# One-hot tables for a TensorE row selection: VectorE's compares read their operand from a PSUM bank in place of SBUF

## The chip, the cores and the metric

The kernel runs on one core of one Trainium2 chip. The metric is the device time of one execution in microseconds. Before the change it is 7756.27 us, the median of three runs (7755.05 to 7759.39).

## What is computed

A graph network on 12,500 nodes with 16 features and 412,500 edges sorted by destination (the reference, cut):

```
w = relu(edgefeats @ fnet_w1 + fnet_b1) @ fnet_w2 + fnet_b2      # per edge, 13 -> 32 -> 16*16
W = w.reshape(-1, nc, nc)
for _ in range(NREPEATS):                                        # NREPEATS = 2
    xj = hx[edge_src]                                            # one row of 16 per edge
    m = jnp.einsum('ei,eio->eo', xj, W)
    agg = jax.ops.segment_sum(m, edge_dst, num_segments=n_nodes)
    agg = agg * inv_deg[:, None]
    hx = _gru_cell(agg, hx, gru_w_ih, gru_w_hh, gru_b_ih, gru_b_hh)
...
x = _layernorm(x + hx)
x = _layernorm(x + L1(x))          # L1: segment_sum of twice gathered rows, over the same edges
```

The step that matters here is `hx[edge_src]` in the second repeat: for each of 412,500 edges the row of its source node has to be fetched.

## The kernel before, in words

Edges go in tiles of 128, eight tiles make an octet (1,024 edges; there are 403), sixteen octets a block (26 blocks, numbered 0 to 25). The program walks the octets twice, once per repeat (`r`), and then runs the GRU cell on all nodes. Between the repeats the table `hx_tab` is written out. All engines run their own instruction list and meet by semaphores alone; `hold(eng, sem, value)` is a wait. Within an octet the order on each engine is fixed by `block_of` of that engine.

In the first repeat, each of the eight tiles of an octet gets its rows by an indirect DMA issued by POOL (`gather`, L881) into one of `RING` = 8 slots of `xg`. In the second repeat, in blocks 2 to 24, POOL gathers six tiles of each octet only, and the other two are **selected on TensorE**. This goes in groups of two octets, so of four tiles or 512 edges; there are 23 x 8 = 184 groups. The node number of an edge is cut in two: bits 7 to 9 ("mid") and the rest ("low"). For a group:

- `cut_bits` (VectorE, L1715 and L1716) makes `low_bits` and `mid_bits` out of the 512 source numbers, as int32 in SBUF.
- `node_hots` (VectorE, L1726) makes nine of the thirteen one-hot tables `node_hot[g]` (128 x 512, bf16): `low_bits` compared with a number per partition. Five are made in part 0, four in part 1. ScalarE makes the other four from `low_bits` in two steps (`act_hots`, L1293 and L1298).
- `row_sums` (TensorE, L1056) multiplies the tables with the node table split in three bf16 parts: 21 matmuls of 512 columns in part 0 (at even octets), 18 in part 1 (at odd octets).
- `mask_rows` (VectorE, L1733) keeps the rows of the right `mid_bits`, `row_folds` (TensorE, L1066) folds them, and `place_rows` (ScalarE, L1279) puts them into `xg`.

The rows of an octet, however they came, are then spread by `spread_rows` (VectorE, L1688, 128 x 1024 elements, with a table that `place_hots`, L1675, has put into a bank) into `xo`, which TensorE's `edge_sums` (L1035 and L1039) needs before anything else of its octet.

On VectorE, an octet's order is: `spread_rows` of this octet; `place_hots` for the next; at odd octets `cut_bits` and part 0 of `node_hots` for a group ahead; at even octets `mask_rows` and part 1 of `node_hots`; then now and then the work for a window of eight octets (`row_hots`, L1742 and L1745, at octets 0 and 8 of a block; `slot_sums`, L1754; `window_out`, L1762). On TensorE it is: `edge_sums`; at even octets part 0 of `row_sums`, at odd ones `row_folds` and part 1; at octet 6 of a block two transposes (L962, L963) of the next block's edge numbers, which ScalarE copies out (L1222, L1223) and for which VectorE's `place_hots` at octet 7 waits; at octets 1 and 9 `window_sums` (L1081), at 3 and 11 `window_merge` (L1095).

The waits of `cut_bits`, which is where the diff begins: it starts when TensorE is through with part 0 of the group before.

```
hold(dve, src_all_in[par], 16 * (pair + 1))
hold(dve, node_hot_used, XG * n + HALF)
hold(dve, rows_masked, n + 1)
```

PSUM has eight banks. In the second repeat banks 0 and 1 take `edge_sums`, 2 and 3 `row_sums`, 6 the windows, 7 transposes and the placed table; banks 4 and 5 take the counting matmuls (`count_octet`), which in the second repeat run in blocks 0 and 1, three octets of the latter at most.

Of the kernel before, what the change touches and what calls it, by code (L numbers as in the profile page):

```python
# [25 lines left out]
I32 = mybir.dt.int32  # L26
# [46 lines left out]
GE = 2 * TP * P  # L73
# [9 lines left out]
LOW = ~(7 * P) & 16383  # L83
# [17 lines left out]
def program(nc, x, src, dst, ef, w1, b1, w2, b2, wih, whh, bih, bhh, out):  # L101
    with ExitStack() as ctx:
        def sb(name, shape, dt=F32):
            return ctx.enter_context(nc.sbuf_tensor(name, shape, dt))
# [4 lines left out]
        def hold(eng, s, value):  # L109

            eng.wait_ge(s, value)
            eng.nop(nofuse=True)
# [139 lines left out]
        node_hot = arena[:, 18560:21888].bitcast(BF16).rearrange("p (g e) -> p g e", g=XG)[:, :, 0:GE]  # L252
        src_all = arena[:, 21888:22912].bitcast(I32).rearrange("p (a e) -> p a e", a=2)[:, :, 0:GE]
        low_bits = arena[:, 22912:23424].bitcast(I32)[:, 0:GE]
# [4 lines left out]
        node_no = sb("node_no", [P, XG])  # L259
# [3 lines left out]
        fold = sb("fold", [P, NC])  # L263

        bank = [ctx.enter_context(nc.psum_tensor(f"bank{k}", [P, 512], F32)) for k in range(8)]


        g_eft = sb("g_eft", [FD, P])
# [1116 lines left out]
        def _(dve):  # L1385
# [263 lines left out]
            for r in range(REPEATS):  # L1649
# [56 lines left out]
                def cut_bits(n, par, pair):  # L1706
# [4 lines that stand above are left out]
                    if not (isinstance(n, int) and n == 0):  # L1711
                        hold(dve, node_hot_done, DHOT * n)
                    if not (isinstance(n, int) and n == 0):
                        hold(dve, hot_apart, AH * 2 * n)
                    dve.tensor_scalar(low_bits[:, :], src_all[:, par, :], LOW, None, ALU.bitwise_and)  # L1715
                    dve.tensor_scalar(mid_bits[:, par, :], src_all[:, par, :], 7, 7, ALU.logical_shift_right,  # L1716
                                      ALU.bitwise_and).then_inc(bits_cut, 1)
                    dve.wait_ge(bits_cut, n + 3)

                def node_hots(n, part):  # L1720

                    gs = DGS[part]
                    if part == 1:
                        hold(dve, node_hot_used, XG * n + XG)
                    for g in gs:
                        ins = dve.tensor_scalar(node_hot[:, g, :], low_bits[:, :], node_no[:, g:g + 1], None, ALU.is_equal  # L1726
                                                ).then_inc(node_hot_done, 1)

                def mask_rows(n, par):
# [35 lines left out]
                def block_of(b, par, i):  # L1765
# [3 lines left out]
                    for o in range(octets_in(b)):  # L1769
# [17 lines left out]
                        if o % 2 == 1 and group_of(r, b, o, 7) is not None:  # L1787
                            cut_bits(group_of(r, b, o, 7), (o + 7) // 2 % 2,
                                     (b + (o + 7) // OPB - B0) * (BG // 2) + (o + 7) % OPB // 4)
                            node_hots(group_of(r, b, o, 7), 0)  # L1790
                        if o % 2 == 0 and group_of(r, b, o, 4) is not None:
                            mask_rows(group_of(r, b, o, 4), (o + 4) // 2 % 2)
                        if o % 2 == 0 and group_of(r, b, o, 6) is not None:
                            node_hots(group_of(r, b, o, 6), 1)
# [213 lines left out]
```

## Time and profile before

| | |
|---|---|
| median of 3 runs | 7756.27 us |
| the profiled execution | 7747.38 us, its span 7745.6 us |
| granted TensorE clock, mean of the span | 0.726 |
| busy, of the span: TensorE, its weight loads | 74%, 48% |
| VectorE, ScalarE, POOL | 48%, 42%, 73% |

A span is the time from the first to the last instruction. Each digit of a slice is a fortieth of it: the first repeat fills slices 1 to 23, the second 24 to 39. Matmuls are pipelined and their ends modelled, so that a row of a timeline may begin a little before the row ahead of it ends. The same holds on VectorE, where an instruction's record overlaps with the next by some 0.08 us: the distance between starts is what one costs in a row of them.

### The profile page before, as it was taken

To read this page: it belongs to the slowest core of one execution; us is meant where nothing else is said; L and a number is where in the kernel's file an instruction comes from. 1 tells how busy PE (TensorE), PEld (TensorE's weight loads), DVE (VectorE), ACT (ScalarE), POOL (GpSimd) and SP (SyncE) were. 2 spreads that over 40 slices of the span, in tenths; PEclk is the share of its full clock that TensorE was granted. 3 is DMA by queue.
4 is the path that set the end of the run, shared out by engine and by line. 5 is a ranking of instruction groups with operands and counts; after the bars stand their busy time and mean duration, and the time that the engine had idled before them with its cause. 6 is when DMAs were issued, how large, how long until landed. Compare 5 with 4: busy or idle time off the path is not lost.

```text
span 7745.6 us, 166222 instructions
## 1 busy us (share of the span) xinstructions
PE 5717.6 (74%) x46247; PEld 3719.4 (48%) x46247; DVE 3740.8 (48%) x10287; ACT 3259.5 (42%) x7565; POOL 5621.4 (73%) x5778
## 2 busy tenths in 40 slices
PE   2566666666666666666665469999999999999975
PEld 1444444444444444444444245555555555555555
DVE  2444444444444444444444435555555555555533
ACT  0455555555555555455553423333333333333321
POOL 5777777777777777777773777777777777777760
PEclk9666565666665666666666668988889888899875
DMA  5222222222222222222221212222222222222221
GB/s 57 32 38 38 38 36 38 38 38 36 38 37 39 36 37 38 37 37 38 37 38 29 45 34 43 44 43 42 45 42 44 43 43 42 43 42 45 42 53 41
DMA packets 1078668, 310.94 MB, mean 40 GB/s; under 512 B 821596, under 2 KB 1076180, under 8 KB 1076689
## 3 DMA queue, kind: packets, MB, share of 16 engines
q1 hardware_dynamic: 893991, 252.31, 16.5%
q0 software_dynamic: 183744, 47.27, 8.5%
q8 instruction: 455, 7.45, 0.4%
q14 instruction: 478, 3.92, 0.2%
HBM read 193.74 MB, written 105.78 MB: 39 GB/s over the span
## 4 chain that ended last, share of the span: by engine, by line
POOL 48%; PE 22%; issue 18%; DVE 6%; DMA 2%; SPq 1%; DVEq 1%; ACT 0%; POOLq 0%; ACTq 0%
POOL xg L881 48%; PE bank L990 5%; PE bank L1056 5%; PE bank L1081 3%; PE bank L1039 2%; DVE arena L1688 2%; DVE hot_phi L1626 2%; PE bank L1095 1%; PE bank L1197 1%; PE bank L1035 1%; DVE fresh L1641 1%; PE bank L1066 1%; DMA xg<-in_x,src_c 1%; DMA arena<-agg 0%; DMA hist<-zeros 0%
## 5 line engine op out<-in xcount | busy, mean ns | idle before, releaser
L881 POOL DMA_INDIRECT xg<-in_x,src_c x3224 | 3085.6, 957 | 1001.3 <-issue 974.0
L881 POOL DMA_INDIRECT xg<-hx_tab,src_c x2488 | 2495.6, 1003 | 830.4 <-issue 752.7
L1056 PE MATMUL bank<-arena 128*128 128x512 bf16 x7176 | 1771.7, 407 | 2.0 <-DVE arena L1726 1.3
L1248 ACT ACTIVATE arena<-steps_no,bias_c 128x401 bf16<-128x401 f32 x3224 | 1716.3, 620 | 16.2 <-DMA hx_tab<-arena 15.7
L1035 PE MATMUL bank<-slot_hot,xg 128*32 128x8 f32 x12896 | 296.4, 196 | 1769.9 <-DVE arena L1688 1769.1
L1035 PEld LDWEIGHTS bank<-slot_hot,xg 128*32 128x32 f32 x12896 | 234.8, 134 | 2141.9 <-issue 2134.4
L990 PE MATMUL bank<-arena,hot_phi 128*125 128x401 bf16 x3224 | 1242.8, 538 | 9.1 <-ACT arena L1248 6.9
L1688 DVE TENSOR_TENSOR arena<-bank,xg 128x1024 f32<-128x1024 f32 x806 | 981.0, 1217 | 536.4 <-DMA xg<-hx_tab,src_c 364.4
L1056 PEld LDWEIGHTS bank<-arena 128*128 128x128 bf16 x7176 | 731.3, 106 | 931.9 <-issue 264.1
L1307 ACT COPY x_sb<-bank 128x16 f32<-128x16 f32 x806 | 136.4, 169 | 2266.8 <-PE bank L1039 2265.2
L1640 DVE TENSOR_TENSOR h_most<-h_most,hwin 125x400 bf16<-125x400 bf16 x403 | 148.7, 369 | 1857.9 <-PE bank L990 1857.9
L990 PEld LDWEIGHTS bank<-arena,hot_phi 128*125 128x125 bf16 x3224 | 651.5, 213 | 534.4 <-issue 334.3
L1039 PE MATMUL bank<-arena,h_sb 128*32 128x128 f32 x12896 | 740.4, 363 | 3.7 <-issue 3.6
L1081 PE MATMUL bank<-w2x,arena 128*128 128x64 f32 x3264 | 728.9, 401 | 0.0
L1081 PEld LDWEIGHTS bank<-w2x,arena 128*128 128x128 f32 x3264 | 718.0, 311 | 0.0
L1726 DVE TENSOR_SCALAR arena<-arena,node_no 128x512 bf16<-128x512 int32 x1656 | 708.4, 491 | 6.5
L1259 ACT COPY eft<-bank 104x128 f32<-104x128 f32 x403 | 106.9, 265 | 1407.6 <-PE bank L1005 1407.1
L1626 DVE TENSOR_SCALAR hot_phi<-cols,phi_c 128x125 bf16<-128x125 f32 x3224 | 668.7, 297 | 26.4 <-issue 26.4
L1293 ACT ACTIVATE arena<-arena,away_no 128x512 bf16<-128x512 int32 x736 | 492.4, 720 | 36.5 <-issue 30.1
L1039 PEld LDWEIGHTS bank<-arena,h_sb 128*32 128x32 f32 x12896 | 457.3, 146 | 9.4 <-issue 5.5
L1298 ACT ACTIVATE arena<-arena 128x512 bf16<-128x512 bf16 x736 | 418.4, 618 | 0.0
L1019 PE MATMUL bank<-w1x,eft 105*128 105x256 f32 x806 | 378.6, 567 | 23.7 <-ACT h_sb L1268 23.3
(201 smaller groups left out, 4375.1 us busy)
## 6 DMA issues: line engine op xcount, KB each, us to landing
xg<-in_x,src_c POOLq DMA_INDIRECT x3224
h_tab<-h_sb SPq DMA_DIRECT2D x403, 128.0 KB
h_sb<-h_tab SPq DMA_DIRECT2D x403, 128.0 KB
arena<-in_src SPq DMA_DIRECT2D x184, 256.0 KB
xg<-hx_tab,src_c POOLq DMA_INDIRECT x2488
hist<-hwin SPq DMA_DIRECT2D x403, 97.7 KB
ef_sb<-in_edge_attr SPq DMA_DIRECT2D x100, 208.0 KB
arena<-hist SPq DMA_DIRECT2D x4, 2539.1 KB
```

The source lines that it names most:

```text
L881: pool.indirect_dma_start(out=xg[:, o % RING, k, 0:NC], out_offset=None, in_=rows_of, in_offset=bass.IndirectOffsetOnAxis(ap=src_c[:, par, ...
L990: mm = pe.matmul(bank[4 + o % 2][0:NP_, 0:NV + 1], hot_phi[:, o % 2, k, 0:NP_], signs[:, o % 2, k, 0:NV + 1], start=(k == 0), stop=(k == O ...
L1035: pe.matmul(bank[o % 2][XW * j:XW * (j + 1), col:col + NS], xg[:, o % RING, k, :], slot_hot[:, par, OT * o + k, :], start=True, stop=True, ...
L1039: mm = pe.matmul(bank[o % 2][HID * j:HID * (j + 1), P * g:P * (g + 1)], h_sb[:, o % HR, k, :], xo[:, o % 2, k, :], start=True, stop=True, ...
L1056: mm = pe.matmul(bank[2 + par][:, 0:GE], xt[:, k, g, :], node_hot[:, g, :], start=(g == 0 and k == 0), stop=(g == XG - 1 and k == PARTS - 1))
L1081: mm = pe.matmul(to[:, :, NC + 1:], sums[:, i::NC], w2x[:, i, :], start=(i == 0), stop=(i == NC - 1))
L1248: act.activation(signs[:, o % 2, k, 0:NV + 1], steps_no[:, :], ACT.Sign, bias=bias_c[:, par, OT * o + k:OT * o + k + 1]).then_inc(act_sign ...
L1293: act.activation(apart[:, k, :], low_bits[:, :], ACT.Abs, bias=away_no[:, g:g + 1]).then_inc(hot_apart, 1)
L1298: act.activation(node_hot[:, g, :], apart[:, k, :], ACT.Relu, bias=1.0, scale=-1.0).then_inc(act_hot_done, 1)
L1626: ins = dve.tensor_scalar(hot_phi[:, o % 2, k, 0:NP_], cols3[:, 0:NP_], phi_c[:, par, OT * o + k:OT * o + k + 1], None, ALU.is_equal)
L1688: dve.tensor_tensor(xo[:, o % 2, :, :].rearrange("p k (n i) -> p k n i", n=NS), hots_at(o).unsqueeze(3).to_broadcast([P, OT, NS, NC]), xg[ ...
L1726: ins = dve.tensor_scalar(node_hot[:, g, :], low_bits[:, :], node_no[:, g:g + 1], None, ALU.is_equal).then_inc(node_hot_done, 1)
```

## The change

After `low_bits` is made in SBUF, the same instruction is given a second time with its output in bank 5 (`low_bank`, 512 int32 values per partition). VectorE's nine compares of a group read `low_bank`. ScalarE still reads `low_bits`, and everything else stays.

```diff
         bank = [ctx.enter_context(nc.psum_tensor(f"bank{k}", [P, 512], F32)) for k in range(8)]
+        low_bank = bank[5][:, 0:GE].bitcast(I32)
...
                     dve.tensor_scalar(low_bits[:, :], src_all[:, par, :], LOW, None, ALU.bitwise_and)
+                    dve.tensor_scalar(low_bank[:, :], src_all[:, par, :], LOW, None, ALU.bitwise_and)
                     dve.tensor_scalar(mid_bits[:, par, :], src_all[:, par, :], 7, 7, ALU.logical_shift_right,
                                       ALU.bitwise_and).then_inc(bits_cut, 1)
...
                     for g in gs:
-                        ins = dve.tensor_scalar(node_hot[:, g, :], low_bits[:, :], node_no[:, g:g + 1], None, ALU.is_equal
+                        ins = dve.tensor_scalar(node_hot[:, g, :], low_bank[:, :], node_no[:, g:g + 1], None, ALU.is_equal
                                                 ).then_inc(node_hot_done, 1)
```

On VectorE, between the `spread_rows` of an odd octet and that of the even octet behind it, the instructions of before are these (`arena` is the SBUF region in which `low_bits`, `mid_bits`, `node_hot` and `xo` lie; ISA and REGISTER_ALU rows are the sequencer's own):

```order
L1688 TENSOR_TENSOR arena<-bank,xg 128x1024
L1675 COPY bank<-slot_hot 128x64
L111 ISA x2
L111 REGISTER_ALU x3
L1715 TENSOR_SCALAR arena<-arena 128x512
L1716 TENSOR_SCALAR arena<-arena 128x512
L1718 REGISTER_ALU
L1726 TENSOR_SCALAR arena<-arena,node_no 128x512 x5
```

And in the changed kernel, at the same place on VectorE (the line numbers are one higher, from the write on two):

```order
L1689 TENSOR_TENSOR arena<-bank,xg 128x1024
L1676 COPY bank<-slot_hot 128x64
L111 ISA x2
L111 REGISTER_ALU x3
L1716 TENSOR_SCALAR arena<-arena 128x512
L1717 TENSOR_SCALAR bank<-arena 128x512
L1718 TENSOR_SCALAR arena<-arena 128x512
L1720 REGISTER_ALU
L1728 TENSOR_SCALAR arena<-bank,node_no 128x512 x5
```

Nothing is moved: one instruction has come in between the two of `cut_bits`, and the compares, at the same place, name a bank as their source.

## Rows read from the trace of the kernel before

**Rows 1.** The page: busy tenths in 40 slices of the span.

```profile
PE   2566666666666666666665469999999999999975
POOL 5777777777777777777773777777777777777760
```

**Rows 2.** Length, busy us (x) of PE, PEld, DVE, ACT, POOL; clock, DMA, GB/s.

```profile
5000.00:7000.00 2000.00, 1880.15 (x16170) 1113.51 (x16170) 1091.79 (x2422) 738.02 (x1683) 1536.15 (x1523) 0.89 0.22 43
```

**Rows 3.** Groups on POOL, of 5000 to 7000 us.

```profile
L881 POOL DMA_INDIRECT xg<-hx_tab,src_c x1523 | 1537.0, 1009 | 464.2 <-issue 461.4 <-PE bank L1039 2.7
```

**Rows 4.** POOL in order of time, around octets 6 and 7 of a block.

```profile
5534.44 1.18 POOL L881 DMA_INDIRECT xg<-hx_tab,src_c  x1 [0.30 <-issue]
5535.93 0.94 POOL L881 DMA_INDIRECT xg<-hx_tab,src_c  x1 [0.30 <-issue]
```

**Rows 5.** Waits of TensorE, 5000 to 7000 us: total, times, longest.

```profile
PE bank L1035 <- DVE arena L1688: 114.0, 46, 4.7
```

**Rows 6.** Groups on VectorE, of 5000 to 7000 us.

```profile
L1726 DVE TENSOR_SCALAR arena<-arena,node_no 128x512 bf16<-128x512 int32 x1143 | 489.1, 491 | 4.5
L1688 DVE TENSOR_TENSOR arena<-bank,xg 128x1024 f32<-128x1024 f32 x253 | 308.4, 1219 | 147.5 <-DMA xg<-hx_tab,src_c 139.3 <-issue 3.2 <-PE bank L1039 2.8
...
L1754 DVE COPY a_sb<-bank 128x132 f32<-128x132 f32 x32 | 9.5, 296 | 129.0 <-PE bank L1081 129.0
```

**Rows 7.** VectorE in order of time, octets 5 to 7.

```profile
5532.31 0.43 DVE L1715 TENSOR_SCALAR arena<-arena 128x512 int32<-128x512 int32 x1 [3.88 <-PE bank L1056]
5532.65 0.43 DVE L1716 TENSOR_SCALAR arena<-arena 128x512 int32<-128x512 int32 x1
5533.12 2.09 DVE L1726 TENSOR_SCALAR arena<-arena,node_no 128x512 bf16<-128x512 int32 x5
5535.13 1.21 DVE L1688 TENSOR_TENSOR arena<-bank,xg 128x1024 f32<-128x1024 f32 x1
...
5544.01 0.75 DVE L1733 SCALAR_TENSOR_TENSOR arena<-arena,mid_no,bank 128x512 f32<-128x512 int32 x1
5544.68 1.67 DVE L1726 TENSOR_SCALAR arena<-arena,node_no 128x512 bf16<-128x512 int32 x4
5546.26 1.21 DVE L1688 TENSOR_TENSOR arena<-bank,xg 128x1024 f32<-128x1024 f32 x1
```

**Rows 8.** TensorE in order of time, octets 6 and 7.

```profile
5537.37 0.31 PE L1035 MATMUL bank<-slot_hot,xg 128*32 128x8 f32 x16
...
5547.62 0.40 PE L1035 MATMUL bank<-slot_hot,xg 128*32 128x8 f32 x16 [4.55 <-DVE arena L1688]
...
5550.57 6.73 PE L1056 MATMUL bank<-arena 128*128 128x512 bf16 x18
```

**Rows 9.** VectorE, then TensorE, in order of time, octets 8 and 9.

```profile
5561.54 1.22 DVE L1688 TENSOR_TENSOR arena<-bank,xg 128x1024 f32<-128x1024 f32 x1
...
5562.90 0.28 PE L1035 MATMUL bank<-slot_hot,xg 128*32 128x8 f32 x13 [0.19 <-DVE arena L1688]
```

**Rows 10.** VectorE in order of time, the last octet of a block and the first.

```profile
5609.47 2.21 DVE L1726 TENSOR_SCALAR arena<-arena,node_no 128x512 bf16<-128x512 int32 x5
5614.49 1.23 DVE L1688 TENSOR_TENSOR arena<-bank,xg 128x1024 f32<-128x1024 f32 x1 [2.81 <-DMA xg<-hx_tab,src_c]
```

**Rows 11.** TensorE in order of time, octets 14 to 0.

```profile
5603.50 4.71 PE L1056 MATMUL bank<-arena 128*128 128x512 bf16 x21
...
5609.75 4.04 PE L1056 MATMUL bank<-arena 128*128 128x512 bf16 x18
5615.86 0.28 PE L1035 MATMUL bank<-slot_hot,xg 128*32 128x8 f32 x13 [2.07 <-DVE arena L1688]
...
5617.62 6.29 PE L1056 MATMUL bank<-arena 128*128 128x512 bf16 x21 [0.26 <-DVE arena L1726]
```

**Rows 12.** A short stretch, columns as in rows 2.

```profile
5617.60:5620.80 3.20, 3.18 (x8) 1.16 (x9) 2.07 (x7) 2.79 (x6) 2.59 (x3) 0.50 0.23 52
```

**Rows 13.** A group on VectorE, of 7300 to 7746 us.

```profile
L1890 DVE COPY arena<-bank 125x256 f32 x24 | 10.2, 425 | 15.8 <-PE bank L1174 15.8
```

## The prediction

> **What bounds the kernel now.** I read the page's slices first: POOL and TensorE change places as the busiest engine where the second repeat begins, and TensorE then stands at nine tenths with POOL at seven [rows 1]. Only that repeat runs the changed lines, so I take 2,000 us out of its middle. TensorE is busy for 1880 of them at a granted clock of 0.89, POOL for 1536, VectorE for 1092 [rows 2].
>
> POOL looks idle for 464 us there, but the groups say what ends that idle time: "issue", its own gap between instructions, and TensorE for 2.7 us only [rows 3]. So POOL never stands still for want of a free slot. 1,523 gathers in 2,000 us are 1.313 us each. By `spread_rows`, 253 octets pass in these 2,000 us [rows 6], which makes 126.5 us a block of sixteen; the 96 gathers of a block take 126.1. POOL sets the pace.
>
> TensorE is close behind. It waits for `spread_rows` for 114.0 us in 46 waits [rows 5], so with 253/16 = 15.8 blocks 7.2 us and three waits a block. Two kinds are in it. One is at octet 7: 4.55 us, because VectorE's list there stands until the transposed edge numbers are out, and then has a mask, four compares and the spread to do before TensorE may go on [rows 7, 8]. That has nothing to do with POOL. With 0.19 us at octet 9 [rows 9] it makes 4.7 a block. The rest, 2.5 us, comes where `spread_rows` itself waits for a gather, as at octet 0: 2.81 us on VectorE, 2.07 of it seen by TensorE [rows 10, 11]. So TensorE's own path is only 2.5 us a block shorter than POOL's, and a little more for the clock: behind the wait at octet 0 part 0 of `row_sums` took 6.29 us, at a granted clock of 0.50, against 4.71 for the same 21 matmuls elsewhere [rows 11, 12]. I charge 0.8 us a block for that (such a loss of 1.6 in every second one).
>
> **What the change costs on VectorE.** The compare is one SBUF input of 512 int32, and its starts lie 0.40 us apart (five from 5533.12 to 5535.13), although its own record is 491 ns [rows 6, 7]. No compare with a PSUM input is in the trace. Two copies out of a bank are: 132 elements in 296 ns, 256 in 425 [rows 6, 13], so 1.04 ns an element, which for 512 is 533 ns, where 0.40 us in all means half as much. The nearest row is the mask, L1733: 512 elements, one input in a bank, with a number per partition as the compare has it; from its start to that of the compare behind it are 0.67 us [rows 7]. I take 0.67, 0.27 more for each compare. From below: the copies' line gives 158 + 533 = 691 ns, less the overlap of records of 0.08, so 0.61 or, rounded down, 0.20 more. The second write of `low_bits` is 512 int32 from SBUF into a bank. As fast as into SBUF it would cost 0.34 us (5532.31 to 5532.65 [rows 7]); at 1.04 ns an element 0.27 more, 0.6. I take 0.6 and keep both.
>
> The Trainium skill has this as a rule ("VectorE: DVE Perf Modes", Why PSUM operands drop a tier): the mode which reads one tensor through both SBUF ports can't be had from PSUM, so a 4-byte operand goes at one element a cycle. By that page's table a compare from a bank would be 120 + 512 cycles at 0.96 GHz, an estimate of 0.66 us. The trace agrees with the pace, by the two copies just named.
>
> So the list ahead of an even octet's `spread_rows` (cut and five compares) grows by 0.6 + 5 x 0.27 = 1.95 us, that ahead of an odd one (mask and four compares) by 1.08.
>
> **What of it is hidden.** VectorE starts each list when TensorE ends a part of `row_sums`, and TensorE needs the spread behind it after its next part. Place by place in a block:
> - Octet 6: the spread ends at 5536.34, TensorE wants it at 5537.37 [rows 7, 8]. Where TensorE does wait, 0.14 us lie between the spread's end and its start (5562.76 to 5562.90 [rows 9]). Room: 1.03 - 0.14 = 0.89. Of 1.95 there stay 1.06. Octet 14 has the same list on both engines. At octet 0 the compares end at 5611.68 and TensorE's part 1 at 5613.79 [rows 10, 11]; with the spread's 1.2 put right behind, the room is 0.8 too. Three stalls of 1.1: 3.3 us.
> - Octets 2, 4, 10 and 12: window sums or a merge lie between on TensorE, for which VectorE now waits (129.0 us in 32 waits for the sums, 4.0 each [rows 6]). Octet 8: part 1 ahead of it takes 6.73 us instead of 4.04 [rows 8, 11]. Hidden.
> - Octet 7: nothing hides it, +1.08. Octet 9, where the window's tables are in the list and TensorE already waits: +1.08. Octet 1 has that list too, but behind a stall VectorE goes into it straight from the late spread, without a wait of its own ahead of the mask; between nothing and 1.08 I take +0.5.
> - Octets 3, 5, 11, 13, 15: from the end of part 1 TensorE has its edge sums and the 4.71 us of part 0 ahead, VectorE 0.67 + 1.58 + 1.21 = 3.46 [rows 7, 11]. The 1.25 between them is more than 1.08, and the edge sums stand against VectorE's waking up. Hidden.
>
> New stalls: 3.3 + 2.16 + 0.5 = 6.0 us a block. What TensorE now loses to gathers, 2.5 + 0.8, goes away, since POOL is then ahead. And short stalls may cost the clock: 2.07 us did at octet 0. For the five new ones of about 1.1 us (octet 7 loses its clock already) I take one and a third a block at 1.6: 2.1 us. The sum is 6.0 + 2.1 - 3.3 = 4.8 us a block, in 23 blocks 110 us.
>
> The profiled execution took 7747.38 us, 8.9 less than the median of the runs; I add the difference to the median: **7866 us**.
>
> **What the change could give back.** A gather on POOL takes 0.94 us where VectorE does nothing, and 1.18 where it lies beside compares [rows 4, 7]; the mean is 1.009 [rows 3]. If compares out of a bank don't disturb POOL, its pace rises by at most 0.07 x 96 = 6.7 us a block. By my sum POOL is no longer the bound, so this earns nothing here.
>
> **The rivals.**
> - **POOL is relieved and nothing waits for VectorE (faster).** The mechanism is the one just named; it decides if the longer lists fit, that is, if an even list grows by less than 0.89 us. Then TensorE becomes the bound at 3.3 us a block less than now, 76 us in 23 blocks: 7680 us. For it: compares and slow gathers stand side by side in the rows. Against: five compares at the lower price of 0.20 and the cheapest write make 1.34. Chance 0.08. The Trainium skill's rule ("SBUF — State Buffer", Who interferes with whom) is this one: a VectorE instruction in a two-port mode locks GpSimd out for its whole length, one outside does not. The gathers of 1.18 us beside compares bear it out; it speaks for the change.
> - **Lower prices throughout (no change).** Write 0.34, compares +0.20: stalls of 0.45 at three octets, 0.8 at octets 7 and 9, 0.2 at octet 1, together 3.2, against 3.3 given back, and no clock lost: 7756 us. Chance 0.07.
> - **The clock falls behind each new stall (much slower).** Five times 1.6 us is 8.0 in place of 2.1: 10.7 a block, 246 us: 8002 us. For it: each stall is followed by edge sums and folds, small matmuls. Against: at octet 9 0.19 us costs nothing visible. All five are unlikely, three are not. Chance 0.15.
> - **The change's compares stay as fast from the bank as from SBUF.** Then only the 0.6 of the write is added, and it fits in the room of 0.89; gain and place as with the first rival, in whose 0.08 it is counted.
>
> **How the numbers follow.** The forecast has 0.70, the rivals 0.08, 0.07 and 0.15. The range leaves out the faster case, the no-change case and the upper end of the clock: from 7790 us (half the forecast's stalls) to 7960 us (three and a half of five clocks lost). A measurement can tell from no change about 0.2%, 16 us. Faster 0.09, same 0.06, slower 0.85.
>
> **What would show it.** In the changed profile: compares at 0.67 us from start to start, a record of some 745 ns; the write into the bank 0.6; TensorE's waits for `spread_rows` 11 to 13 us a block instead of 7.2, with new ones at octets 0, 6, 9 and 14; VectorE's wait for gathers near nothing; POOL waiting for TensorE's slots, its gathers nearer to 0.95 us. The forecast is wrong if the room at octets 6 and 14 is larger than I read, if gathers still end VectorE's waits, or if the granted clock moves far from 0.89.

## The result and the profile after

The changed kernel takes 7787.74 us (median of 6 runs, 7777.32 to 7793.49) against 7757.41 us for the kernel before (6 runs, 7755.05 to 7765.62): a ratio of 1.0035, 95% interval [1.0022, 1.0048]. It is slower, as forecast, but by 30 us and not by 110. The profiled execution took 7789.07 us, 41.7 more than that of before; that of before lay 10 us under its median, so the traces differ by a little more than the medians do.

The page's slices, and the middle of the second repeat (columns as in [rows 2]):

```profile
PE   2566666666666666666665469998999999999985
POOL 5777777777777777777773777777777777777750
```

```profile
5000.00:7000.00 2000.00, 1826.19 (x15832) 1085.26 (x15830) 1411.22 (x2505) 722.72 (x1649) 1449.23 (x1512) 0.91 0.20 42
```

VectorE's busy time rose from 1092 to 1411 us in 2,000. TensorE's fell, and its granted clock rose, from 0.89 to 0.91. The groups on VectorE and POOL in the same 2,000 us (count, then busy us and mean ns of one, then idle time and what ended it):

```profile
L1728 DVE TENSOR_SCALAR arena<-bank,node_no 128x512 bf16<-128x512 int32 x1118 | 758.4, 743 | 4.4
L1689 DVE TENSOR_TENSOR arena<-bank,xg 128x1024 f32<-128x1024 f32 x249 | 302.8, 1216 | 8.1 <-issue 8.0
...
L1717 DVE TENSOR_SCALAR bank<-arena 128x512 int32<-128x512 int32 x125 | 85.4, 683 | 0.0
```

```profile
L882 POOL DMA_INDIRECT xg<-hx_tab,src_c x1512 | 1450.3, 959 | 551.1 <-issue 440.6 <-PE bank L1040 110.4
```

A compare from the bank has a record of 743 ns where one from SBUF had 491 [rows 6]. `spread_rows` no longer waits for any gather (139.3 us before). POOL's gather fell from 1009 to 959 ns [rows 3], and POOL now waits 110.4 us for TensorE to free its slots. So POOL is relieved and is not the bound any more. (A slot of `xg` holds a whole octet, so with eight of them POOL may be some eight octets ahead of TensorE before it has to wait.) TensorE's waits for `spread_rows`:

```profile
PE bank L1036 <- DVE arena L1689: 163.4, 86, 5.6
```

With 249/16 = 15.6 blocks this is 10.5 us a block and 5.5 waits, where it was 7.2 and 3 [rows 5]. VectorE in order of time around octets 6 and 7 of a block, to be held against [rows 7]:

```profile
5038.47 0.43 DVE L1716 TENSOR_SCALAR arena<-arena 128x512 int32<-128x512 int32 x1 [3.30 <-PE bank L1057]
5038.82 0.69 DVE L1717 TENSOR_SCALAR bank<-arena 128x512 int32<-128x512 int32 x1
5039.41 0.42 DVE L1718 TENSOR_SCALAR arena<-arena 128x512 int32<-128x512 int32 x1
5039.86 3.39 DVE L1728 TENSOR_SCALAR arena<-bank,node_no 128x512 bf16<-128x512 int32 x5
5043.16 1.22 DVE L1689 TENSOR_TENSOR arena<-bank,xg 128x1024 f32<-128x1024 f32 x1
...
5051.09 0.75 DVE L1735 SCALAR_TENSOR_TENSOR arena<-arena,mid_no,bank 128x512 f32<-128x512 int32 x1
5051.76 2.72 DVE L1728 TENSOR_SCALAR arena<-bank,node_no 128x512 bf16<-128x512 int32 x4
```

Five compares from 5039.86 to 5043.16 are 0.66 us each, the write is 0.59 (5038.82 to 5039.41). TensorE in order of time, octets 5 to 9, to be held against [rows 8, 9]:

```profile
5039.56 4.05 PE L1057 MATMUL bank<-arena 128*128 128x512 bf16 x18
5044.52 0.28 PE L1036 MATMUL bank<-slot_hot,xg 128*32 128x8 f32 x13 [0.92 <-DVE arena L1689]
...
5045.23 4.71 PE L1057 MATMUL bank<-arena 128*128 128x512 bf16 x21
...
5055.75 0.40 PE L1036 MATMUL bank<-slot_hot,xg 128*32 128x8 f32 x16 [5.60 <-DVE arena L1689]
...
5058.71 5.37 PE L1057 MATMUL bank<-arena 128*128 128x512 bf16 x18
...
5070.37 0.28 PE L1036 MATMUL bank<-slot_hot,xg 128*32 128x8 f32 x13 [0.94 <-DVE arena L1689]
```

The new stalls stand where they were forecast: 0.92 at octet 6, 5.60 instead of 4.55 at octet 7, 0.94 instead of 0.19 at octet 9. Two things are otherwise. Behind the stall at octet 6, part 0 took 4.71 us, as the same 21 matmuls did elsewhere before [rows 11], at a granted clock of 1.00. And behind the longer stall at octet 7, part 1 took 5.37 us where it had taken 6.73.

The length of a block, from the start of octet 7 in block 3 to that in block 22, 19 blocks later. Before:

```profile
4789.85 0.41 PE L1035 MATMUL bank<-slot_hot,xg 128*32 128x8 f32 x16 [4.55 <-DVE arena L1688]
...
7186.50 0.40 PE L1035 MATMUL bank<-slot_hot,xg 128*32 128x8 f32 x16 [4.55 <-DVE arena L1688]
```

After:

```profile
4797.07 0.41 PE L1036 MATMUL bank<-slot_hot,xg 128*32 128x8 f32 x16 [5.60 <-DVE arena L1689]
...
7240.15 0.40 PE L1036 MATMUL bank<-slot_hot,xg 128*32 128x8 f32 x16 [5.60 <-DVE arena L1689]
```

That is 126.1 and 128.6 us a block: 2.45 us more, not 4.8. The two stretches as wholes, before and after (columns as in [rows 2]):

```profile
4789.85:7186.50 2396.65, 2249.68 (x19342) 1331.50 (x19343) 1311.51 (x2908) 883.31 (x2014) 1840.46 (x1826) 0.89 0.22 43
```

```profile
4797.07:7240.15 2443.08, 2233.84 (x19343) 1327.28 (x19344) 1724.05 (x3060) 883.51 (x2014) 1776.24 (x1854) 0.91 0.20 42
```

For the same matmuls TensorE was busy 15.8 us less, 0.8 us a block, at a higher granted clock. It waited for `spread_rows` 197.2 us instead of 140.9, 3.0 us a block more. The other 0.3 us are idle time that the profile puts down to "issue". POOL began 1,826 gathers before and 1,854 after, where 19 blocks take 1,824: in the changed kernel it got almost five octets ahead.

Of the 41.7 us between the two spans 7.2 lie ahead of this stretch and 46.4 in it, and 12.0 are given back behind it (7745.6 - 7186.5 = 559.1 us before, 7787.3 - 7240.15 = 547.1 after). Of the 7.2, 5.3 stand already at the start of block 1 of the second repeat, ahead of any changed line; in the fifteen traces kept, this start varies from 4445.9 to 4453.4 us.

### The profile page after: what moved, and what is told of

It reads as the page before. It is cut to its first block, busy times and chain, and to the rows that moved or that the text cites. A ratio compares the mean times of both kernels' runs of the same rounds, so it can differ in the third digit from the quotient of the medians.

```text
span 7787.3 us, 166406 instructions
## 1 busy us (share of the span) xinstructions
PE 5680.5 (73%) x46247; PEld 3701.3 (48%) x46247; DVE 4241.9 (54%) x10471; ACT 3260.9 (42%) x7565; POOL 5516.8 (71%) x5778
## 4 chain that ended last, share of the span: by engine, by line
PE 36%; POOL 33%; issue 14%; DVE 11%; DMA 2%; SPq 1%; DVEq 1%; ACT 0%; POOLq 0%; ACTq 0%
POOL xg L882 33%; PE bank L1057 16%; PE bank L1082 5%; DVE arena L1728 4%; PE bank L991 4%; PE bank L1040 3%; DVE arena L1689 3%; PE bank L1096 2%; PE bank L1067 2%; PE bank L1036 2%; PE bank L1198 1%; DVE hot_phi L1627 1%; DVE arena L1747 1%; PE bank L1100 1%; DMA xg<-in_x,src_c 1%
## 5 line engine op out<-in xcount | busy, mean ns | idle before, releaser
L882 POOL DMA_INDIRECT xg<-hx_tab,src_c x2488 | 2387.2, 959 | 945.0 <-issue 734.6
L1057 PE MATMUL bank<-arena 128*128 128x512 bf16 x7176 | 1747.3, 402 | 1.9 <-DVE arena L1728 0.8
L1728 DVE TENSOR_SCALAR arena<-bank,node_no 128x512 bf16<-128x512 int32 x1656 | 1123.3, 743 | 6.5
```

The lines of the kernel that those rows point to most:

```text
L882: pool.indirect_dma_start(out=xg[:, o % RING, k, 0:NC], out_offset=None, in_=rows_of, in_offset=bass.IndirectOffsetOnAxis(ap=src_c[:, par, ...
L1057: mm = pe.matmul(bank[2 + par][:, 0:GE], xt[:, k, g, :], node_hot[:, g, :], start=(g == 0 and k == 0), stop=(g == XG - 1 and k == PARTS - 1))
L1728: ins = dve.tensor_scalar(node_hot[:, g, :], low_bank[:, :], node_no[:, g:g + 1], None, ALU.is_equal).then_inc(node_hot_done, 1)
```

## The experiments

All on one core like the kernel; ratios are to the kernel before, timed beside each (its median stands in brackets), with 95% intervals.

| kernel | median us (before) | ratio |
|---|---|---|
| write only | 7746.05 (7750.85) | 0.9995 [0.9986, 1.0004] |
| SBUF compares, padded one by one | 7768.09 (7750.85) | 1.0019 [1.0010, 1.0028] |
| SBUF compares, padded in one piece | 7774.47 (7757.36) | 1.0016 [1.0007, 1.0025] |
| two SBUF inputs | 7769.45 (7757.36) | 1.0016 [1.0007, 1.0025] |
| early transposes, compares from SBUF | 7737.29 (7750.85) | 0.9980 [0.9971, 0.9989] |
| early transposes, compares from the bank | 7647.31 (7750.85) | 0.9865 [0.9850, 0.9880] |
| bank for part 1 alone | 7717.34 (7749.37) | 0.9959 [0.9945, 0.9973] |
| bank for part 0 alone | 7701.62 (7749.37) | 0.9940 [0.9926, 0.9954] |
| five compares, from the bank | 7659.82 (7749.37) | 0.9885 [0.9870, 0.9900] |
| five compares, from SBUF | 7682.39 (7749.37) | 0.9914 [0.9901, 0.9928] |
| before, delay ahead of octet 6 | 7753.30 (7757.36) | 0.9994 [0.9984, 1.0003] |
| before, delay ahead of octet 7 | 7748.78 (7757.36) | 0.9989 [0.9979, 0.9998] |
| change without the stall at octet 6 | 7752.28 (7753.29) | 0.9998 [0.9989, 1.0007] |

**The write alone.** The second write of the low bits stays; the compares go back to SBUF.

```diff
-                        ins = dve.tensor_scalar(node_hot[:, g, :], low_bank[:, :], ...
+                        ins = dve.tensor_scalar(node_hot[:, g, :], low_bits[:, :], ...
```

> The second write of the low bits into the bank stays, the compares read SBUF again. Theory A (two paths per block: POOL's pace, 126 us, and TensorE's own path, some 123 us plus what VectorE's lists overrun their room): 0.6 us more ahead of even octets fits into the room of 0.9, POOL stays the bound, 7757 us within 10; the time of the change comes from the compares. Rival B (the added write itself, which also holds back ScalarE's tables, costs the 30 us): 7775 to 7790 us.

Measured 7746.05 us, 11 below the 7757 expected, but not to be told from the kernel before beside it (7750.85). The 0.6 us of the write fits into the room ahead of octets 6, 14 and 0; by itself it costs nothing. What the change costs comes with the compares.

**The longer lists without relief for POOL.** Compares from SBUF, the write kept, and padding so that the lists are about as long as in the change: first a small copy ahead of each compare, then, in a second kernel, reduces in one piece behind them, three ahead of even octets and two ahead of odd ones.

```diff
+                        dve.tensor_copy(pad[:, g - 2 * part, :], bank[5][:, 0:158])
                         ins = dve.tensor_scalar(node_hot[:, g, :], low_bits[:, :], ...
```

> The write into the bank stays, the compares read SBUF, and ahead of each stands a copy of 158 elements from the bank into a spare region, about 0.25 us, so that VectorE's lists are as long as in the change while POOL stays disturbed by the compares. Theory A (TensorE's path with its stalls is the bound of the changed kernel, relief of POOL earns nothing): within 15 us of the change, 7775 to 7800 us, TensorE's waits for the spread 10 to 11 us a block. Rival C (the relief of POOL is what kept the loss small; without it the predicted 100 us are lost): 7830 to 7880 us.

```diff
                     for g in gs:
                         ins = dve.tensor_scalar(node_hot[:, g, :], low_bits[:, :], ...
+                    if part == 0:
+                        dve.tensor_reduce(arena[:, 25480:25481], cols3[:, 0:336], AX, ALU.max)
...
+                    else:
+                        dve.tensor_reduce(arena[:, 25490:25491], cols3[:, 0:384], AX, ALU.max)
...
```

> As the padded run, but the padding stands in one piece behind the SBUF compares of each list (max reduces over an SBUF constant, 1.3 us behind five compares, 1.0 behind four), so that the compares follow each other as in the kernel before and POOL gets no gaps between them. The write into the bank stays. Theory A (TensorE's path sets the changed kernel's time): POOL's gathers near 1.005 us again, and still within 20 us of the change, 7770 to 7805 us. Rival C (POOL's relief is what kept the loss small): 7830 us or more.

The first was no full test: with a gap behind each compare POOL's gathers took 969 ns, near the 959 of the change, so POOL was relieved all the same; its time, 7768.09 us, is 7 us under theory A's range. The second was a full test. POOL's groups and TensorE's waits in it, 5000 to 7000 us:

```profile
L882 POOL DMA_INDIRECT xg<-hx_tab,src_c x1530 | 1533.0, 1002 | 467.6 <-issue 457.0 <-PE bank L1040 10.6
```

```profile
PE bank L1036 <- DVE arena L1689: 155.8, 86, 5.6
```

The gathers are disturbed as before (1002 ns), TensorE waits in as many places as in the change, and the time is 7774.47 us, 1.0016 of before against the change's 1.0035. Over the same 19 blocks a block takes 128.1 us, 0.5 less than in the change, and its stalls are 0.5 us shorter. VectorE waits for no gather here either, so that even at 1002 ns POOL is not the bound. With about the same lists and none of the relief it is no slower than the change, and rival C's 7830 us is far off. So inside the changed kernel POOL's relief earns nothing, and the loss is that of the lists. That the loss was smaller than forecast isn't the relief's doing either.

**The same length without a bank.** A compare with two SBUF inputs, with no write into a bank. That it is as slow as one from the bank is seen below.

```diff
-                        ins = dve.tensor_scalar(node_hot[:, g, :], low_bits[:, :], node_no[:, g:g + 1], None, ALU.is_equal
+                        ins = dve.scalar_tensor_tensor(out=node_hot[:, g, :], in0=low_bits[:, :], scalar=node_no[:, g:g + 1],
+                                                       in1=zeros[:, 0:GE], op0=ALU.is_equal, op1=ALU.add
...
```

> No bank: the compare is done by an instruction with two SBUF inputs, (low bits == number) + zeros, one element a cycle, 0.67 us apart, and the write into the bank is not there. Lists grow by 1.35 us (even) and 1.08 (odd). Theory J (what disturbs POOL is the fast mode of the compare, and any slower form relieves it): gathers near 0.96 us, TensorE's stalls 0.6 us shorter at three octets than in the change, 7735 to 7760 us. Rival K (an instruction with two SBUF inputs disturbs POOL as well, as its gathers read their indices in SBUF): gathers at 1.05 us or more, 7800 us or more. The Trainium skill (SBUF - State Buffer, Who interferes with whom) says that two SBUF inputs contend with a GpSimd instruction that reads SBUF, which would make it K.

The compare's group and POOL's, 5000 to 7000 us:

```profile
L1726 DVE SCALAR_TENSOR_TENSOR arena<-arena,node_no,zeros 128x512 bf16<-128x512 int32 x1138 | 775.8, 745 | 4.5
...
L881 POOL DMA_INDIRECT xg<-hx_tab,src_c x1516 | 1539.3, 1015 | 462.4 <-issue 460.5 <-PE bank L1039 1.8
```

As slow as from the bank (745 ns), and the gathers at 1015 ns as disturbed as before. The disturbance expected by K was 1050 or more and by J 960; it is neither's number, and the time, 7769 us, lies above J's 7760 and below K's 7800. POOL still sets the pace: `spread_rows` waits for gathers for 52.3 us of the 2,000, and POOL for slots for 1.8. So being slow does not by itself relieve POOL, and J falls; K's size was too high. A slow compare with one SBUF input was not tried. By the Trainium skill ("SBUF — State Buffer", Who interferes with whom) an instruction with two SBUF inputs gets in the way of a GpSimd instruction that reads SBUF; this trace agrees that the gathers are not relieved.

**The stall at octet 7 taken away.** In the second repeat TensorE's transposes come right behind the edge sums of octet 6, and ScalarE copies them out ahead of its tables (at the old place both stay in the first repeat only); once on the kernel before, once on the change.

```diff
                         edge_sums(b, o, par)
+                        if r == 1 and o == 6 and not (known and b >= HB - 1):
+                            turn_edges(r, b + 1, 1 - par)
...
                         sums_out(b, o)
+                        if r == 1 and o == 6 and not (known and b >= HB - 1):
+                            edges_out(r, b + 1, 1 - par)
```

> The kernel before, but in the second repeat the two transposes of the next block's edge numbers at octet 6 come right behind the edge sums, and ScalarE copies them out ahead of its tables, so that the stall of 4.5 us at octet 7 should go. Theory A (POOL sets the pace of the kernel before): hardly any gain although TensorE loses its longest stall, 7745 to 7765 us, TensorE waits for gathers elsewhere instead. Rival D (TensorE's path sets the time): 4.5 us and some clock in 23 blocks, 7610 to 7650 us.

> The changed kernel with the same earlier transposes. Theory A: TensorE's path loses its stall of 5.6 us at octet 7 and falls to some 122 us a block, POOL undisturbed by compares needs 121: both bounds give way together, 7787 - 6 x 23 = about 7650 us, and compares from the bank are then worth 80 us or more against the same kernel with compares from SBUF. Rival D (relief of POOL is worth nothing): the same time as the SBUF version with early transposes or more.

On the kernel before this gave 0.2% (7737.29 us, 8 under theory A's range and 87 over rival D's), though TensorE lost its longest stall. What ended VectorE's waits there in 2,000 us:

```profile
DVE arena L1692 <- DMA xg<-hx_tab,src_c: 321.8, 123, 4.3
```

139.3 us of waiting for gathers have become 321.8: the stall has only moved, because POOL sets the pace. On the changed kernel it gave 140 us, to **7647.31 us, 0.9865 of before**, the fastest of all. There POOL is the bound again (`spread_rows` waits for gathers for 75.8 us of the 2,000), at its relieved pace of 2000/1581 = 1.265 us a gather, or 121.4 a block:

```profile
L882 POOL DMA_INDIRECT xg<-hx_tab,src_c x1581 | 1519.5, 961 | 481.8 <-issue 477.3 <-PE bank L1040 4.6
```

The same edit of the compares costs 30 us in one kernel and earns 90 (7737.29 to 7647.31) in another which differs from it by the place of two transposes.

**One part alone from the bank.**

```diff
-                        ins = dve.tensor_scalar(node_hot[:, g, :], low_bank[:, :], ...
+                        ins = dve.tensor_scalar(node_hot[:, g, :], (low_bank if part == 1 else low_bits)[:, :], ...
```

> Only the four compares of part 1 read the bank; the five of part 0 read SBUF; the write stays. Lists: 0.6 us more ahead of even octets (fits), 1.05 more ahead of odd ones, so new waits only at octets 7 and 9. Theory A (two paths): TensorE's path 122.8 + 2 = 125 us a block, POOL partly relieved 124 to 125: between no change and 25 us faster than before, 7725 to 7755 us. Rival E (each compare from the bank costs its share of the change's loss, four ninths of it): some 7765 us.

> Only the five compares of part 0 read the bank; those of part 1 read SBUF. New waits at octets 0, 6 and 14, none at 7 and 9. Theory A: TensorE's path 122.8 + 3.2 = 126 us a block, POOL 123 to 124: about as before, 7745 to 7765 us. Rival E (five ninths of the loss): some 7772 us.

Both are faster than before, by 32 and 48 us, where theory A had 25 and 4 at the most. POOL's gathers are about half relieved (980 and 977 ns). For part 0 alone:

```profile
L882 POOL DMA_INDIRECT xg<-hx_tab,src_c x1561 | 1525.5, 977 | 475.7 <-issue 473.0 <-PE bank L1040 2.7
```

So the loss is not made of shares, as E had it. POOL waits 2.7 us for slots, and yet it isn't the bound any more: VectorE waits for no gather in either kernel, and over the 19 blocks POOL begins 1,847 and 1,848 gathers where 1,824 are taken, so it runs ahead and its ring is only not yet full. TensorE's path sets the pace, at 124.7 and 124.6 us a block. That is less than POOL's 126.1 of before, since about half of the new stalls are there, and the path for part 0 came out shorter than the 126 expected. Behind octet 7 of block 22 another 15.8 and 18.8 us are gained on the 559.1 of before.

**Fewer compares, the lists as short as before.** After the first group VectorE renews three and two tables instead of five and four.

```diff
-DGS = ([0, 1, 2, 3, 4], [7, 8, 9, 10])
-DHOTS = (5, 9)
+DGS = ([0, 1, 2], [7, 8])
...
+DHOTS = (3, 5)
```

> The changed kernel, but after the first group VectorE renews only three tables in part 0 and two in part 1 (TensorE goes on with stale ones, so the rows that it selects are wrong); compares from the bank. Lists are then 0.6 longer than before at even octets and 0.3 shorter at odd ones: the stalls of the change go, POOL's relief stays whole. Theory A: TensorE's path some 122.5 us a block, about 80 us faster than before: 7665 to 7690 us. Rival F (POOL's relief is worth nothing in itself): 7745 to 7760 us.

> The kernel before with the same three and two compares (stale tables otherwise, wrong rows), from SBUF. POOL is disturbed by five compares instead of nine. Theory A: POOL's pace falls by four ninths of 5 us to some 124 us a block and stays the bound: 7700 to 7725 us, slower than the version from the bank by 20 to 50 us. Rival F: both versions with few compares take the same time.

7659.82 us from the bank, 7682.39 from SBUF: with room for the slower compare the bank wins by 23 us. Theory A had 20 to 50 between them, where rival F had nothing; both came out lower than expected, by 5 and 18 us at the nearest.

**The clock.** In the change TensorE's time outside its stalls is (2000 - 163.4)/15.56 = 118.0 us a block, against (2000 - 114.0)/15.81 = 119.3 before: the clock gave back some 1.3 us by this count, 0.8 by TensorE's busy time in the 19 blocks, instead of taking 1.3. Octet by octet, means of the 19 blocks without the stalls, octet 7 is 0.9 us shorter and octet 1 0.5, octet 12 is 0.8 longer, and the others are within 0.25. Octet 7 is the largest part, so I put one delay at a time into the kernel before, in VectorE's list ahead of octet 6 or of octet 7, and in the end took the stall at octet 6 out of the change. In the diff stand both delays, each of which is in a kernel of its own, with four reduces at octet 5 and two at octet 6.

```diff
                             node_hots(group_of(r, b, o, 7), 0)
+                            if o == 5:
+                                dve.tensor_reduce(arena[:, 25480:25481], cols3[:, 0:384], AX, ALU.max)
...
                             node_hots(group_of(r, b, o, 6), 1)
+                            if o == 6:
+                                dve.tensor_reduce(arena[:, 25480:25481], cols3[:, 0:384], AX, ALU.max)
...
```

> The kernel before with 1.9 us of reduces (four over an SBUF constant) in VectorE's list ahead of octet 6 alone, so one new stall of 1.0 us a block there. Read off: how long TensorE has half its clock in octets 6 and 7 together (9.9 us a block before, 7.2 in the change). Theory G (a short stall at octet 6 makes the half-clock stretch around the long stall at octet 7 shorter, which is where the change got clock back): about 7 us, octets 6 and 7 together no longer than before, total time within 10 us of before. Rival H (the longer stall at octet 7 does it): 9.9 us as before.

> The kernel before with 1.0 us of reduces (two over an SBUF constant) in VectorE's list ahead of octet 7 alone, so the stall there is 5.6 us and not 4.6, and nothing else is changed. Theory G: half clock in octets 6 and 7 stays near 10 us, octets 6 and 7 take 0.5 us longer. Rival H: half clock falls to some 7 us and the two octets take no longer than before. Total time by both within 15 us of before, since POOL sets the pace.

> The changed kernel, but in the one list ahead of octet 6 the five compares read SBUF, so that the stall of 1.0 us at octet 6 should go and all else stays. Theory G (that stall shortens the half-clock stretch around the stall at octet 7, and so is nearly paid for): half clock in octets 6 and 7 goes back from 6.8 to about 10 us, octets 6 and 7 together lose little, block and total as in the change within 0.5 us a block, 7775 to 7795 us. Rival L (each stall costs its own length, the clock has nothing to do with that stall): 1.0 us in 23 blocks faster than the change, 7755 to 7770 us.

The diff of the last is one argument, which makes the part 0 of that one list read `low_bits`:

```diff
-                            node_hots(group_of(r, b, o, 7), 0)
+                            node_hots(group_of(r, b, o, 7), 0, sbuf=o == 5)
```

Octets 6 and 7 of one block, from the first matmul of octet 6 to that of octet 8 (columns as in [rows 2]; the last but two is the granted clock). Before, with a stall of 4.6 us at octet 7 and none at 6:

```profile
5288.35:5308.13 19.78, 15.21 (x115) 7.67 (x114) 7.96 (x17) 6.17 (x15) 15.23 (x15) 0.74 0.23 45
```

Before with a stall of 1.0 us put in front of octet 6:

```profile
5288.21:5307.14 18.93, 14.38 (x114) 7.46 (x114) 7.96 (x17) 6.18 (x15) 14.55 (x15) 0.82 0.18 38
```

Before with the stall at octet 7 made 1.0 us longer:

```profile
5285.74:5306.03 20.29, 14.63 (x115) 7.49 (x114) 8.94 (x19) 6.17 (x15) 15.41 (x17) 0.75 0.19 41
```

The change, with both:

```profile
5300.57:5320.08 19.51, 13.87 (x113) 7.34 (x113) 10.92 (x18) 6.18 (x15) 14.76 (x16) 0.83 0.18 37
```

The change without the stall at octet 6:

```profile
5168.27:5188.38 20.11, 14.13 (x112) 7.50 (x113) 10.95 (x18) 6.29 (x15) 15.10 (x16) 0.75 0.23 46
```

In these five blocks the granted clock of the two octets is 0.82 to 0.83 where TensorE stalled for 1 us at octet 6, and 0.74 to 0.75 where it had not. It is not so in every block. Of the 19, the higher value holds in all 19 with the delay ahead of octet 6 and in 17 in the change; without a stall at octet 6 it holds in 2 (before), 4 (longer stall at octet 7) and 1 (the last kernel), and the lower one in the others (0.76 once, in the change). So the short stall shortens the stretch at half the clock around the long one, and the length of the long one matters little. Over the 19 blocks octets 6 and 7 get 0.6 us shorter by it, from 19.6 to 19.0 and from 20.3 to 19.7: over half of that stall's own 1.0 us. Theory G holds in both directions for this place, and H falls.

For the whole time it doesn't. Without that stall the change takes 7752.28 us, 35 less than with it by the medians, 29 by the ratios (0.9998 and 1.0035), where G expected no difference to speak of; it lies 3 us under L's range too. A block there is 1.9 us shorter, over the same 19 blocks. Of that -1.1 is the stall and +0.6 comes back in octets 6 and 7; the other -1.4 are the sum of octets 0, 2, 10 and 12 (-0.8, -0.3, -0.3, -0.7) and 4 (+0.7), where stretches at half the clock lie in other places than in the change although nothing in their lists has changed. What decides those I can't say; no run here separates them. By the whole block, then, this stall of 1.0 us cost 1.9 and was not paid back.

## Why the prediction was wrong

The direction and the mechanism held; the size did not, 30 us for 110, and the median lies just below the range.

- **POOL the bound before, TensorE 2.5 us a block behind it:** right. With the stall at octet 7 gone the kernel before gained 0.2% only, and VectorE's waits for gathers rose from 139.3 to 321.8 us.
- **The prices:** compare 0.67 forecast, 0.66 measured, record 745 and 743 ns; write 0.6 and 0.59.
- **The room and the new stalls:** forecast 1.06 at octet 6, 1.1 at 14 and 0, +1.08 at 7 and 9, +0.5 at 1, in all 10.7 us a block with those that stay. Measured, as means of the 19 blocks: 1.03 at octet 6, 1.22 at 14, 1.30 at 0, 5.60 at 7, 0.94 at 9 and 0.29 at 1, in all 10.4, where before it was 7.4. What was lost to gathers went away, as forecast. Net +3.0 us a block, and 0.3 of other idle time, where I had +3.5.
- **The clock, the step that failed:** "short stalls may cost the clock", 2.1 us a block for a third of the new stalls less 0.8 given back, so +1.3. I had sized it on one stall of 2.07 us and applied it to stalls of 1 us. The rows show no clock lost right behind the stall at octet 6 (4.71 us for part 0). By TensorE's busy time for the same matmuls the term was -0.8. Against +1.3 that is 2.1 us in 23 blocks, 49 us, the larger part of the miss. That the stall at octet 6 gives 0.6 us back in octets 6 and 7 is shown, by putting it in and by taking it out. The sum over the block is not: without that stall the block got 1.9 us shorter, so the stall does not explain why the clock term came out below nothing, and what moves the half-clock stretches at the other octets is open.
- **Blocks times 23 and nothing else:** the sum took all 23 blocks as alike and the ends as they were. Behind octet 7 of block 22 the change is 12.0 us quicker, where the two selecting blocks that follow should have cost it about 5. The 12.0 us are won in the last seven octets: before, `spread_rows` waits there for gathers for 43.8 us, in the change for 27.0, and only at the last two, because POOL had come almost five octets ahead. No run was made for this, but the fifteen traces agree: in the seven kernels in which POOL got 22 or more gathers ahead over the 19 blocks, 533 to 547 us lie behind the stretch, in the eight in which it did not 550 to 566. The rest of the difference between 42 us and 30 is that the profiled run of before was 10 us under its median.
- **The ends of the range** don't come out of its own terms: half the stalls alone gives 3.0 + 2.1 - 3.3 = 1.8 us a block or 7798 us, not 7790, and three and a half clocks 8.3 or 7947, not 7960.
- **Rival "POOL is relieved and nothing waits":** its gain is real where TensorE's path has room: 90 us for the bank with early transposes, 23 with five compares. Its condition, that an even list grow by less than 0.89 us, was too narrow: with early transposes the lists are the full 1.95 us longer and the gain is there. The rule of the Trainium skill that it names ("SBUF — State Buffer", Who interferes with whom) asks for one thing more, at most one SBUF input. For a compare from a bank this case's traces agree (1009 to 959 ns), and the compare with two SBUF inputs (1015 ns) shows what the condition is for.
- **Rival "the clock falls behind each new stall":** out; the term had the other sign. I gave it 0.15, and gave no chance to a clock that rises. Without any term for the clock the sum is 6.0 - 2.5 = 3.5 us a block, 80 us.

## What to carry to other kernels

When two engines are within a few per cent of each other, an edit that frees one and loads the other is worth the difference of two paths, and both have to be priced per block: the same compares from a bank cost 30 us, gained 48 when only five of nine were moved, and were worth 90 once a stall of 5 us on the other path was gone. Price the new stalls place by place from start times and room; that worked to 0.35 us at every octet and to 0.5 in the net of a block. To see which engine sets the pace, ask who waits for whose data over a long stretch: an engine that never waits for slots may only be filling its ring. Don't price the clock from one stall of another length; keep it as a range on both sides of nothing.

## What the hardware showed that I had not expected

- A stall of 1.0 us on TensorE, one octet ahead of a stall of 4.6 us, raised the granted clock of these two octets from 0.74 to 0.82, so that 0.6 us of its price came back there. Over the whole block it did not: taking such a stall out of the change made a block 1.9 us shorter.
- POOL's indirect gathers are disturbed by VectorE's compares from SBUF when these stand in a row (1009 and 1002 ns) but little when a short copy out of a bank stands between them (969). A compare of two SBUF inputs, slow as it is, disturbs as much (1015).
- Writing a bank is nearly as slow as reading one: the write of 512 int32 values has a record of 683 ns and 0.59 us from start to start (a compare from the bank 743 and 0.66), the same operation into SBUF one of 0.43 us and 0.35.
